# Gated attention stage: the order of single projections and chunks of maxima, and the placing of rank and normalization operations

### What does this kernel compute?

```python
def _L0_ffn_ref(x, Wq, Wkv, Ws, Wd, Wo):
    # H = 8 heads, E = 5 experts, DH = 64, K = 3
    ss = jax.nn.sigmoid(x @ Ws).reshape(b, t, H, E)
    sd = jax.nn.sigmoid(x @ Wd).reshape(b, t, H, E)
    ms, md = _topk_mask(ss, K), _topk_mask(sd, K)
    ss_g, sd_g = ss * ms, sd * md
    q5 = (x @ Wq).reshape(b, t, H, E, DH)
    kv = (x @ Wkv).reshape(b, t, 2, H, E, DH)
    k5, v5 = kv[:, :, 0], kv[:, :, 1]
    q = jnp.einsum('bthed,bthe->bhtd', q5, sd_g)
    k = jnp.einsum('bthed,bthe->bhtd', k5, ss_g)
    v = jnp.einsum('bthed,bthe->bhtd', v5, ss_g)
    attn = jax.nn.softmax(jnp.einsum('bhid,bhjd->bhij', q * scale, k), axis=-1)
    out = jnp.einsum('bhij,bhjd->bihd', attn, v)
    o5 = jnp.einsum('bthd,dm->bthm', out, Wo).reshape(b, t, H, E, DIM)
    return jnp.einsum('bthem,bthe->btm', o5, md)

x = _layernorm(x + _L0_attn_ref(...))
x = _layernorm(x + _L0_ffn_ref(x, ...))      # the stage with the gates
x = _layernorm(x + _L1_attn_ref(...))
x = _layernorm(x + _L1_ffn_ref(...))
```

### Which lines change?

It has four parts, all in this stage. In a unit with exactly one projection and one chunk (units 4 to 9), TensorE and VectorE do the projection first, in the borrowed bank as before, and the chunk behind it, in `mx`. The ranking of the experts is cut from six jobs, of which the first writes five constants and the others do three operations each, into sixteen: the first as before, the other fifteen of one operation each; they lie in units 0 to 9 and 11 of the pair that had its last three jobs, none in the pair before. The row normalization moves from units 13 to 15 of a batch's second pair and 2, 3, 6 and 7 of its third to units 2 to 6 and 9 of the third. `TOPS` follows the number of jobs. The loop over units 12 to 15 is only written in another way.

```diff
--- before.py
+++ after.py
@@ -52,7 +52,7 @@
 ROWS = 16
 NROW = P // ROWS
 RINGP = 5
-TOPS, TOPC = E0 + 1, 8 + 3 * (E0 - 1)
+TOPS, TOPC = 4 + 3 * (E0 - 1), 8 + 3 * (E0 - 1)
 
 
 class Pairs:
@@ -981,17 +981,16 @@
                 out[3 + i].append(("zp", g - 1, i))
         out[10].append(("rs", 2 * g))
         out[11].append(("zt", g, 0))
-        for i in range(4):
-            out[12 + i].append(("zp", g, i))
+        for i, u in enumerate((12, 13, 14, 15)):
+            out[u].append(("zp", g, i))
         gated, ranked = {0: 1, 3: 2, 7: 3}.get(g), {1: 1, 4: 2, 8: 3}.get(g)
         if gated is not None:
             for u, job in ((6, ("gx", gated, 0)), (7, ("gx", gated, 1)), (8, ("gl", gated, 0)),
-                           (9, ("gl", gated, 1)), (10, ("top", gated, 0)), (11, ("top", gated, 1)),
-                           (14, ("top", gated, 2))):
+                           (9, ("gl", gated, 1))):
                 out[u].append(job)
         if ranked is not None:
-            for k, u in enumerate((8, 9, 11)):
-                out[u].append(("top", ranked, 3 + k))
+            for n, u in enumerate((0, 0, 1, 2, 3, 4, 4, 5, 5, 6, 6, 7, 7, 8, 9, 11)):
+                out[u].append(("top", ranked, n))
         if p == 0 and b > 0:
             for u, job in ((6, ("gt", b - 1, 0)), (7, ("gt", b - 1, 1)), (8, ("gt", b - 1, 2)),
                            (9, ("gt", b - 1, 3)), (12, ("y", b - 1, 0)), (13, ("gt", b - 1, 4)),
@@ -1004,7 +1003,7 @@
         if p == 1 and b + 1 < B:
             for k in range(2):
                 out[12 + k].append(("xs", b + 1, k))
-        for n, (of, u) in enumerate(((1, 13), (1, 14), (1, 15), (2, 2), (2, 3), (2, 6), (2, 7))):
+        for n, (of, u) in enumerate(((2, 2), (2, 3), (2, 4), (2, 5), (2, 6), (2, 6), (2, 9))):
             if p == of and b > 0:
                 out[u].append(("ln", b - 1, n))
         return out
@@ -1364,10 +1363,13 @@
                 steps = [t for t in todo if t[0] == "pj"]
                 chunks = [t for t in todo if t[0] == "mx"]
                 early = 1 if steps else 2
-                for t in chunks[:early]:
+                behind = len(steps) == 1 and len(chunks) == 1
+                for t in chunks[:0 if behind else early]:
                     maxima(t[1], t[2], second(todo, t, k))
                 for n, t in enumerate(steps):
                     project(t[1], t[2], k if n == 0 else None)
+                for t in chunks[:early if behind else 0]:
+                    maxima(t[1], t[2])
                 for t in todo:
                     if t[0] in GMISC:
                         misc_job(t)
@@ -1587,34 +1589,36 @@
                 dve.wait_ge(xh_done, 2 * b + c + 1)
                 tt(xl[:, half(c)], xT[:, half(c)], f32(xh[:, half(c)]), ALU.subtract).then_inc(xl_done, 1)
 
-            def top_experts(b, k):
+            def top_experts(b, n):
 
                 gates, kept = gate[:, b % 2, :, :], keep[:, :, :]
-                at = TOPC * b + E0 + 3 * (k - 1)
-                if k == 0:
+                k, part = divmod(n + 2, 3)
+                if n == 0:
                     dve.wait_ge(sig_done, 2 * b + 2)
                     for e in range(E0):
                         nc.vector.memset(kept[:, e, :], float(E0 - 1 - e)).then_inc(top_step, 1)
-                elif k < E0:
+                    return
+                dve.wait_ge(top_step, TOPC * b + E0 + n - 1)
+                if k < E0:
                     later, earlier, won = slice(k, E0), slice(0, E0 - k), beats[:, 0:E0 - k, :]
-                    dve.wait_ge(top_step, at)
-                    tt(won, gates[:, earlier, :], gates[:, later, :], ALU.is_ge).then_inc(top_step, 1)
-                    dve.wait_ge(top_step, at + 1)
-                    tt(kept[:, later, :], kept[:, later, :], won, ALU.add).then_inc(top_step, 1)
-                    dve.wait_ge(top_step, at + 2)
-                    tt(kept[:, earlier, :], kept[:, earlier, :], won, ALU.subtract).then_inc(top_step, 1)
+                    if part == 0:
+                        ins = tt(won, gates[:, earlier, :], gates[:, later, :], ALU.is_ge)
+                    elif part == 1:
+                        ins = tt(kept[:, later, :], kept[:, later, :], won, ALU.add)
+                    else:
+                        ins = tt(kept[:, earlier, :], kept[:, earlier, :], won, ALU.subtract)
+                elif part == 0:
+                    ins = nc.vector.tensor_scalar(kept, kept, float(TOP) - 0.5, None, ALU.is_lt)
+                elif part == 1:
+                    ins = tt(gates, gates, kept, ALU.mult)
                 else:
-                    dve.wait_ge(top_step, at)
-                    nc.vector.tensor_scalar(kept, kept, float(TOP) - 0.5, None, ALU.is_lt)\
-                        .then_inc(top_step, 1)
-                    dve.wait_ge(top_step, at + 1)
-                    tt(gates, gates, kept, ALU.mult).then_inc(top_step, 1)
                     if b >= 2:
                         dve.wait_ge(share_done, 2 * NP * (b - 1))
-                    nc.vector.tensor_copy(
+                    ins = nc.vector.tensor_copy(
                         keep_d[:, b % 2, :, :, :],
-                        kept.rearrange("p e (i s h) -> p e i s h", i=NB, s=2)[:, :, :, 1, :])\
-                        .then_inc(top_step, 1)
+                        kept.rearrange("p e (i s h) -> p e i s h", i=NB, s=2)[:, :, :, 1, :])
+                ins.then_inc(top_step, 1)
+                if n == TOPS - 1:
                     dve.wait_ge(top_step, TOPC * (b + 1))
                     dve.sem_inc(top_done, 1)
 
@@ -1696,6 +1700,8 @@
                 steps = [t for t in todo if t[0] == "pj"]
                 chunks = [t for t in todo if t[0] == "mx"]
                 early = chunks[:1] if steps else chunks[:2]
+                if len(steps) == 1 and len(chunks) == 1:
+                    early = []
                 for t in early:
                     maxima(t[1], t[2], second(todo, t, k))
                 for n, t in enumerate(steps):
```

### What does the profiler show before the change?

One profiled execution on the slowest core, in us unless ns is written; L12 is line 12 of the kernel. 1 busy time (PEld: TensorE's weight loads), 2 busy tenths in 40 slices (PEclk: granted clock), 3 DMA queues, 4 the chain that ended last, 5 costly groups with the idle time before them and its releaser, 6 DMA issues. The chain is left out here.

```text
span 4327.6 us, 62571 instructions
## 1 busy us (share of the span) xinstructions
PE 3832.9 (89%) x22170; PEld 2166.8 (50%) x22170; DVE 3238.8 (75%) x5670; ACT 1926.0 (45%) x3478; POOL 2941.0 (68%) x2166
## 2 busy tenths in 40 slices
PE   7998998989788989889899848999999999999964
PEld 4554555545355555555555424555455445545533
DVE  5887868868487877877877647887888788878826
ACT  3443544434354555454455313444444344434423
POOL 2776767757445877877887926777777677767740
PEclk9999999999888999999999958999999999999987
DMA  3000000000110000100100031211222121212121
GB/s 55 23 20 15 24 14 25 10 6 1 40 46 19 28 28 19 38 28 19 33 28 10 6 63 28 43 30 30 40 38 37 30 40 30 45 26 39 19 59 30
DMA packets 98072, 125.87 MB, mean 29 GB/s; under 512 B 28929, under 2 KB 76481, under 8 KB 97761
## 3 DMA queue, kind: packets, MB, share of 16 engines
q1 hardware_dynamic: 97760, 121.86, 13.1%
HBM read 103.69 MB, written 18.12 MB: 28 GB/s over the span
## 5 line engine op out<-in xcount | busy, mean ns | idle before, releaser
L857 POOL TENSOR_TENSOR s_psum_p<-s_psum_p,s_prob 128x1024 f32<-128x1024 f32 (+3 forms) x640 | 1335.5, 2087 | 371.0 <-ACT s_prob L562 320.7
L562 ACT ACTIVATE s_prob<-s_sT 128x1024 f32<-128x1024 f32 (+2 forms) x896 | 791.8, 931 | 843.4 <-DVE s_sT L713 473.8
L459 PE MATMUL s_pv<-s_prob,s_vp 128*64 128x512 f32 (+3 forms) x3584 | 795.7, 565 | 4.8 <-POOL s_prob L842 4.8
L669 DVE CUSTOM_DVE_ANT_0 s_mx<-s_mx,s_strip 128x512 f32<-128x512 f32 x628 | 421.8, 713 | 162.4 <-PE s_mx L415 159.1
L1746 POOL TENSOR_TENSOR s_psum_p<-s_psum_p,s_prob 128x1024 f32<-128x1024 f32 x192 | 462.5, 2409 | 105.9 <-ACT s_prob L1469 104.1
L1469 ACT ACTIVATE s_prob<-s_sT 128x1024 f32<-128x1024 f32 x256 | 262.7, 1026 | 585.5 <-PE s_sT L1333 585.5
L415 PE MATMUL s_mx<-s_bh,s_ah 64*128 64x512 f32 (+2 forms) x1756 | 396.2, 447 | 102.9 <-DVE s_bm L659 58.7
L718 DVE RECIPROCAL s_recip<-s_recip 128x128 f32<-128x128 f32 x512 | 452.5, 921 | 35.5 <-ACT s_recip L509 35.5
L857 POOL TENSOR_TENSOR s_psum_p<-s_prob 128x1024 f32<-128x1024 f32 (+1 forms) x128 | 288.5, 2254 | 197.0 <-ACT s_prob L562 194.3
L459 PEld LDWEIGHTS s_pv<-s_prob,s_vp 128*64 128x64 f32 x3584 | 218.8, 137 | 371.7 <-issue 288.3
L415 PEld LDWEIGHTS s_mx<-s_bh,s_ah 64*128 64x128 f32 x1756 | 165.8, 185 | 449.9 <-issue 191.0
(11 more groups left out here) (291 smaller groups left out, 7256.3 us busy)
## 6 DMA issues: line engine op xcount, KB each, us to landing
s_strip<-bias_rows SPq DMA_DIRECT2D x256, 144.0 KB, 5.7
s_wr<-gated_weights SPq DMA_DIRECT2D x32, 960.0 KB, 4.8
s_near<-bias_rows SPq DMA_DIRECT2D x256, 48.0 KB, 2.0
x<-s_x SPq DMA_DIRECT2D x10, 512.0 KB, 3.4
s_x<-x SPq DMA_DIRECT2D x8, 512.0 KB, 5.1
gated_weights<-s_side_hi SPq DMA_DIRECT2D x8, 480.0 KB, 2.6
gated_weights<-s_side_lo SPq DMA_DIRECT2D x8, 480.0 KB, 2.9
s_x<-in_L_attn_x_dram SPq DMA_DIRECT2D x4, 512.0 KB, 5.3
```

Source lines behind the costliest of these rows:

```text
L459: last = mm(pv[heads(hd), lo:CH], vp[:, g // VP % 2, j, at:at + DH], prob[:, k % PR, hd, lo:CH], start=j == 0, stop=end)
L562: nc.scalar.activation(prob[:, k % PR, :, lo:CH], sT[:, k % 2, :, lo:CH], ACT.Exp, scale=st.scale).then_inc(exp_done, 1)
L669: last = nc.vector.tensor_tensor_reduce(out=mx[:, hd, :], in0=mx[:, hd, :], in1=strip[:, g % 2, hd, first:first + CH], scale=1.0, scalar=N ...
L857: nc.gpsimd.tensor_tensor(out[:, :, lo:CH], src, p[:, :, lo:CH], ALU.add)\
```

### How fast was the old version?

| quantity | value |
|---|---|
| time, median of 3 runs | 4331.12 us (4328.69 to 4333.49) |
| profiled execution: time, span | 4329.32 us, 4327.6 us |
| mean granted TensorE clock | 0.954 |
| whole span, busy: PE, DVE, ACT, POOL | 3832.9, 3238.8, 1926.0, 2941.0 us |
| 1250 to 2450 us (pairs of the gated stage), busy: PE | 1085.17 of 1200 us |
| 1250 to 2450 us, busy: DVE | 908.45 us |
| 1250 to 2450 us, busy: ACT, POOL | 612.80, 908.68 us |

### What was expected?

The prediction took TensorE, working in order with 115 us idle in the gated stage, as the bound. Order 14 us plus ranks 4, normalization even, less 2 for chunk-bank waits, gave 16 us off 4331: 4315 us, range 4301 to 4329.

### Did it help?

Change in run time: -1.2%.

The changed kernel takes 4276.26 us (4273.78 to 4278.9), the kernel before 4329.9 us in the same session: the ratio is 0.9879, with a 95% interval of 0.9864 to 0.9893. It is 53.6 us faster, over three times the 16 us forecast, and outside the range. TensorE's idle time in the gated stage fell from 114 to 54 us.

A forecast was written before the change was run, and what follows sets the result against it.

The forecast's parts named there:

- 16 us forecast: Whole kernel: 14 us from the new order plus 4 from the ranks, less 2 for new chunk-bank waits in unit 10.
- the ranks at 4 us: Expert ranks on VectorE: one operation to a unit instead of three saves half of a 9 us loss, 4 us.
- the order at 12: Units 4 to 9: projection before chunk lets VectorE scale sooner and scores start earlier; 14 us, less 2 in unit 10.
- the normalization at none: Row normalization: wide operations move from units with three chunks into single ones, about even.
- the 0.5 us: Three batches with six rank units each: perhaps 0.5 us lost a unit, 9 us.
- the 115 us of the prediction: Gated stage: TensorE, busy 1085 of 1200 us, idles 115 us, all that a new order can win.
- 45 of 84: Units 4 to 9: projection and single chunk meet 84 times; 45 counted as gaining about 0.3 us each, 14 us.
- matmul work and data are unchanged: Whole change: matmul work and data stay the same, so no term was added for them.
- The loss in unit 10: Unit 10: unit 9's late reduction meets an early chunk, giving new waits on the chunk bank, 2 us.
- The way to the other side: Units 0 to 9: ranks and normalization delay projections' scaling 1 us in 25 units; 4340 us; chance of slower 0.11.

### Why was the prediction wrong?

It had the direction, and all three of its terms (the ranks at 4 us, the order at 12, the normalization at none) were wrong in size.

**The main cause of the gain is the rank operations, counted at 4 us and worth 50.6.** The prediction said that three batches with six rank units lose perhaps 0.5 us a unit, 9 us, and that one operation to a unit saves half of it. With the rank part alone the kernel took 4281.43 instead of 4332.05 us, on average 2.8 us for each of the 18 units (50.6 / 18). The failed step is the 0.5 us, which came from no row. The one rank operation that it showed, a copy of 2.47 us, lies in pair 4, and TensorE's waits around it are 0.6 us each. But the first unit of pair 4, whose scaling stood behind the last rank job of pair 3, took 10.91 us, where the same unit took 5.38 us after the change. The longest waits, 4.6 and 3.8 us, stood in the list of waits, and were taken as part of sums that single projections might explain. A third entry of that list, TensorE's waits for the chunk bank (26.8 us, the longest 3.7 us), was not priced at all; the wait of 3.73 us stood behind a rank job, and with the change the entry is 16.5 us, the longest 1.7 us.

Three things made a rank job dear:

- *It stood in front of work that TensorE was about to wait for.* In the old places it delayed the reductions ahead of units with three chunks (8.68 us for a unit that takes 4.21 without it) and the scaling of a double projection at the start of a pair. Moving the six jobs as they were, each of three operations, into the first ten units of the second pair gained 38.5 us.
- *Three operations came at once.* Cutting them up in and about the old places gained 24.5 us; in the new places it was worth the last 12 us.
- *The stall slowed the matmuls behind it.* After a wait of 4.59 us a pair of matmuls took 0.66 instead of 0.40 us. With the rank part alone TensorE's idle time in the stage fell by 22.7 us and its busy time by another 22.3 us (1121.73 to 1099.47), with the same matmuls, and the time at TensorE's lower clock level (1.2 instead of 2.4 GHz) fell from 78 to 20 us. A sum made of idle time alone, as the 115 us of the prediction were, can't contain that half.

**The new order of projection and chunk, counted at 12 us, brings nothing.** The prediction said that about 0.3 us come off each unit whose wait shows, 45 of 84, less 2 us in unit 10. With the order alone the kernel took 4331.71 against 4332.05 us. The wait was read rightly: in the changed kernel VectorE's scaling started 2.80 us after the scores instead of 3.02 (1665.66 - 1662.86, and 1697.01 - 1693.99), and the wait of 0.38 us went. What failed is "matmul work and data are unchanged", read as "matmul time is unchanged". The chunk and the scores both run on 64 rows and stood side by side; the projection, on 128 rows, now stands between them. With the order alone TensorE had 24.1 us less idle time and 24.1 us more busy time. In unit 5, where nothing waited before, it costs 0.34 us in pair 2 of the changed kernel (5.60 to 5.94 us), and units that waited gained only about 0.1 to 0.3 us. A second price came on top: behind the row sums in unit 5 the granted clock now falls to its lower level in some pairs, which it never did there in the kernel before. With the order alone this happened in five pairs (pair 2: 7.51 instead of 5.60 us) and cost about 7 us, in the changed kernel in four and about 6 us; both are estimates from the unit lengths. Why the clock falls there is open. The loss in unit 10 came much as forecast, 0.1 to 0.3 us in twelve pairs of the changed kernel.

**The normalization, counted as about even, is worth 9.8 us** (95% interval 6.5 to 14.7 us; 4322.26 against 4332.05 us when done alone). The prediction looked at the number of chunks in the units and not at what follows them. In pair 5 a wide subtraction of 1.88 us in unit 15 delayed the scaling in unit 0 of the next pair, which took 7.80 us and takes 5.40 now. That kind of stall explains only part: in the trace with the normalization alone the stage is 3.9 us shorter, and where the rest comes from is open.

**The way to the other side did not happen.** The prediction feared delays of 1 us in 25 units that get ranks and normalization. With the ranks alone unit 4 of pairs 4 and 8 is 1.1 us longer, and yet the six pairs with ranks together are 46.8 us shorter. The unit of these pairs that grew most in the changed kernel, unit 5 of pair 4 (7.46 instead of 5.55 us), is not such a delay: with ranks and normalization but the old order it takes 5.55 us, and in the changed kernel TensorE is busy all through it at a granted clock of 0.77.

Not settled are what each of the small gaps at a change between 64 and 128 rows is made of, why the clock falls behind the row sums, and whether the order costs the changed kernel a few us: with ranks and normalization alone it took 4271.86 us (60.3 us gained), with the order added 4276.26 us (53.6 us gained), and the intervals overlap.

### What carries over to other kernels?

Price a job on a helper engine by what stands behind it and by the longest waits in the list, unit by unit, before pricing a change that saves a little in every unit: the few stalls of 4 us outweighed the many of 0.4 us, and each was paid a second time in slow matmuls. Put such jobs where the helper engine idles before its next deadline, and one operation at a time. Before reordering matmuls to close a gap, look whether the new neighbours use the array in the same row tiling, and compare idle and busy time together, and the granted clock of the units that only seem unchanged.

### What did the runs show of the hardware beyond that?

The same rank operations on VectorE took 53.3 us before and 33.7 us after. These are the six lines of the three batches in the stage, by group sums; the largest of before:

```profile
L1605 DVE TENSOR_TENSOR s_keep<-s_keep,s_beats 128x512 f32<-128x512 f32 (+3 forms) x12 | 19.6, 1636 | 0.4
L1601 DVE TENSOR_TENSOR s_beats<-s_gate 128x512 f32<-128x512 f32 (+3 forms) x12 | 12.9, 1071 | 0.0
```

and the same of the changed kernel:

```profile
L1609 DVE TENSOR_TENSOR s_keep<-s_keep,s_beats 128x512 f32<-128x512 f32 (+3 forms) x12 | 11.5, 961 | 0.2
L1605 DVE TENSOR_TENSOR s_beats<-s_gate 128x512 f32<-128x512 f32 (+3 forms) x12 | 7.5, 623 | 0.2
```

With the six jobs moved as they were it is 35.9 us, with sixteen jobs in and about the old places 40.9 us, and with the whole rank change alone 33.2 us. An operation on 512 elements per partition took from 0.68 to 2.72 us before. A long one stands beside an addition on GpSimd; VectorE of the kernel before:

```profile
1566.53 0.69 DVE L1603 TENSOR_TENSOR s_keep<-s_keep,s_beats 128x512 f32<-128x512 f32 x1
1567.26 2.72 DVE L1605 TENSOR_TENSOR s_keep<-s_keep,s_beats 128x512 f32<-128x512 f32 x1
```

and GpSimd:

```profile
1566.92 2.50 POOL L1746 TENSOR_TENSOR s_psum_p<-s_psum_p,s_prob 128x1024 f32<-128x1024 f32 x1 [0.97 <-ACT s_prob L1469]
```

The Trainium skill says that GpSimd shares its SBUF interfaces with VectorE, with contention when a VectorE instruction has two SBUF inputs ("GPSIMD Engine Reference", Key points). The rows agree: the operation has two such inputs and runs beside GpSimd's for 2.2 of its 2.7 us. The shorter one ahead of it has two as well and lies beside GpSimd's for its last 0.3 us only. No run here moved the one away from the other on purpose, so how much of the 50.6 us came by way of this, and how much by the place alone, is open; of VectorE's own time for these operations the runs took off 20 us at most (53.3 to 33.2).
